# Third attention and its norm taken tile by tile, and the last gating cut in three: an eight-layer gated transformer block on 8 cores

### Which function is being tuned?

```python
def _L3_xattn_ref(texto, imagen, Wq, bq, Wk, bk, Wv, bv):
    q, k, v = texto @ Wq + bq, imagen @ Wk + bk, imagen @ Wv + bv      # 256 x 128 each
    attn = softmax(einsum('bqd,bkd->bqk', q, k) / sqrt(128), axis=-1)   # 256 x 256
    return einsum('bqk,bkd->bqd', attn, v)

def _L3_ffn_ref(x, router, experts_gate, experts_up, experts_down, shared_gate, shared_up, shared_down):
    shared_out = (silu(x @ shared_gate) * (x @ shared_up)) @ shared_down
    topk_probs, topk_idx = top_k(softmax(x @ router, axis=-1), 2)       # 2 of 8 experts
    coef = sum(one_hot(topk_idx, 8) * topk_probs[..., None], axis=2)
    gate = einsum('th,ehd->etd', x, experts_gate)                       # d = 64
    up = einsum('th,ehd->etd', x, experts_up)
    expert_out = einsum('etd,edh->eth', silu(gate) * up, experts_down)
    return einsum('eth,te->th', expert_out, coef) + shared_out

x = x + tanh(g_xattn[3]) * _L3_xattn_ref(_layernorm(x), ctx, ...)
x = x + tanh(g_ffn[3]) * _L3_ffn_ref(_layernorm(x), ...)
```

### What was edited?

The third attention gets a new order of steps. Before: both softmaxes, both turns, the load of the Silu table, both output products, both additions with their statistics, then both centrings and both norms. After: softmax 0, turn 0, softmax 1, output product 0, turn 1, table load, output product 1; then addition, statistics, centring and norm of tile 0, and the same of tile 1. The last gating of tile 1 is cut in parts of 256, 128 and 128 columns in place of 256 and 256, each with its own turn (a bank of its own), its own eviction and its own wait in the down product; tile 0 keeps two halves. Of the multiplications of zeros, four ahead of the turn of a3 tile 0 go; four ahead of turn_p3 0 become two ahead of turn_p3 1; five ahead of the turn of f3 tile 0 become four ahead of that of tile 1; three ahead of the turn of f2 tile 1 become two.

```diff
--- before.py
+++ after.py
@@ -114,19 +114,25 @@
 NC = NJ // 2
 NI = NC * TT
 
+GATED3 = [[(0, E // 2), (E // 2, E // 2)], [(0, E // 2), (E // 2, E // 4), (3 * E // 4, E // 4)]]
+
+
+def gated3_no(j, part):
+
+    return sum(len(parts) for parts in GATED3[:j]) + part
+
+
+def f3T_no(j, part):
+
+    return gated3_no(j, part) + j + 1
+
+
 QUERY_TILES = [(0, 1), (1, 1), (2, 2), (4, 2), (6, 2)]
 
 
 def order_of_steps():
     def turn(name):
         return [("turn", (name, j)) for j in range(TT)]
-
-    def added(name, norm):
-
-        return [s for j in range(TT) for s in ((name, j), ("stats", (norm, j)))]
-
-    def normed(name):
-        return [("center", (name, j)) for j in range(TT)] + [("norm", (name, j)) for j in range(TT)] + turn(name)
 
     weight_op = [0]
 
@@ -178,10 +184,11 @@
     o += [("gateup2", 1), ("abs_h", 0), ("m3", 0), ("bias3", 0), ("quant_h", (1, 0, QH_SCALED)), ("abs_h", 1), ("exp_table", 1)]
     o += [("quant_h", (0, QH_SCALED, QH_OPS)), ("quant_h", (1, QH_SCALED, QH_OPS))] + both("gate2") + [s for j in range(TT) for s in (("turn_h", j), ("down2", j))]
     o += [s for j in range(TT) for s in (("add_down2", j), ("stats", ("a3", j)), ("center", ("a3", j)), ("norm", ("a3", j)))]
-    o += [s for j in range(TT) for s in (("turn", ("a3", j)), ("s3", j))] + both("p3") + both("turn_p3") + [("silu_table", 1)] + both("weight3") + both("out3") + added("add_out3", "f3")
-    o += normed("f3") + [("logits3", 0), ("gate_up3", 0), ("route", "3"), ("shared3", 0), ("ff3", 0), ("gate_up3", 1), ("shared3", 1)]
+    o += [s for j in range(TT) for s in (("turn", ("a3", j)), ("s3", j))] + [("p3", 0), ("turn_p3", 0), ("p3", 1), ("out3", 0), ("turn_p3", 1), ("silu_table", 1)]
+    o += both("weight3") + [("out3", 1)] + [s for j in range(TT) for s in (("add_out3", j), ("stats", ("f3", j)), ("center", ("f3", j)), ("norm", ("f3", j)))]
+    o += turn("f3") + [("logits3", 0), ("gate_up3", 0), ("route", "3"), ("shared3", 0), ("ff3", 0), ("gate_up3", 1), ("shared3", 1)]
     o += [("gates3", 0), ("gated3", 0), ("ff3", 1), ("turn_f3", (0, 0)), ("turn_f3", (0, 1)), ("turn_f3", (0, 2)), ("gates3", 1), ("gated3", 1), ("turn_f3", (1, 0))]
-    o += [("down3", 0), ("turn_f3", (1, 1)), ("turn_f3", (1, 2)), ("down3", 1)] + both("add_down3")
+    o += [("down3", 0), ("turn_f3", (1, 1)), ("turn_f3", (1, 2)), ("turn_f3", (1, 3)), ("down3", 1)] + both("add_down3")
     return o
 
 
@@ -265,7 +272,7 @@
         return [(("sh3", k), ("shared3", k + 1)), (("g3", k), ("silu3", k + 1)), (("u3", k), ("u3_used", k + 1))]
     if step == "turn_f3":
         j, part = k
-        return [(("turn_f3", k), ("f3T_ready", 3 * j + part + 1))]
+        return [(("turn_f3", k), ("f3T_ready", f3T_no(j, part)))]
     if step == "down3":
         return [(("down3", k), ("x_final", k + 1))]
     return []
@@ -323,8 +330,8 @@
         FILL_NO[_tile] = _filled[_tile[0]]
 
 
-FILLERS = {("turn", ("f2", 0)): [(3, None, 0)], ("turn", ("f2", 1)): [(3, None, 0)], ("turn_h", 0): [(7, "u2_used", TT), (7, "fp4_scaled", 2 * TT)], ("turn", ("a3", 0)): [(4, None, 0)],
-            ("turn_p3", 0): [(4, None, 0)], ("turn", ("f3", 0)): [(5, None, 0)], ("logits3", 0): [(2, None, 0)], ("turn_f3", (0, 0)): [(2, None, 0)]}
+FILLERS = {("turn", ("f2", 0)): [(3, None, 0)], ("turn", ("f2", 1)): [(2, None, 0)], ("turn_h", 0): [(7, "u2_used", TT), (7, "fp4_scaled", 2 * TT)],
+            ("turn_p3", 1): [(2, None, 0)], ("turn", ("f3", 1)): [(4, None, 0)], ("logits3", 0): [(2, None, 0)], ("turn_f3", (0, 0)): [(2, None, 0)]}
 
 
 def flamingo_core(nc, dram, out):
@@ -466,7 +473,8 @@
 
             if part == 0:
                 return NE3, D
-            return (part - 1) * NE3 // 2, NE3 // 2
+            first, n = GATED3[j][part - 1]
+            return first * I3, n * I3
 
         def some(t, u, n):
             return t[:, u, :] if n == 1 else t[:, u:u + n, :]
@@ -1152,8 +1160,8 @@
                     after(routed)
                     dve.wait_ge(EV["u3_used"], k + 1)
                     e3 = AF[:, k, 0:NE3].rearrange("p (e d) -> p e d", e=E)
-                    for h in (slice(0, E // 2), slice(E // 2, E)):
-                        n = h.stop - h.start
+                    for first, n in GATED3[k]:
+                        h = slice(first, first + n)
                         V.tensor_tensor(e3[:, h, :], e3[:, h, :], G[:, k, h].unsqueeze(2).broadcast_to([P, n, I3]), ALU.mult).then_inc(EV["gated3"], 1)
                 if step == "add_down3":
                     add_to_x(("down3", k), 3, 1, "x_final")
@@ -1463,14 +1471,15 @@
                         pe.wait_ge(EV["shared3"], j + 1)
                         turned(("turn_f3", k), [AF[:, j, NE3:N3]])
                     else:
-                        pe.wait_ge(EV["gated3"], 2 * j + part)
+                        pe.wait_ge(EV["gated3"], gated3_no(j, part))
                         c, n = f3_part(j, part)
                         turned(("turn_f3", k), [AF[:, j, i:i + P] for i in range(c, c + n, P)])
                 if step == "down3":
                     b = until_free("down3", k)[:, 0:D]
                     order = [K3 - 1] + list(range(K3 - 1))
                     for i in order:
-                        pe.wait_ge(EV["f3T_ready"], 3 * k + (1 if i == K3 - 1 else 2 if i < (K3 - 1) // 2 else 3))
+                        part = 0 if i == K3 - 1 else next(p for p, (first, n) in enumerate(GATED3[k], 1) if first * I3 <= i * P < (first + n) * I3)
+                        pe.wait_ge(EV["f3T_ready"], f3T_no(k, part))
                         o = AT["L3d"][0] + i * P
                         z = mm(b, col(A3F[:, k, :], i), STAGE[:, o:o + P], start=i == order[0], stop=i == order[-1])
                     fill(z, "down3", k)
```

### Where does the old version spend its time?

One profiled execution on the slowest core, in us unless ns is written; L12 is line 12 of the kernel. 1 busy time (PEld: TensorE's weight loads), 2 busy tenths in 40 slices (PEclk: granted clock), 3 DMA queues, 4 the chain that ended last, 5 costly groups with the idle time before them and its releaser, 6 DMA issues.

```text
span 127.1 us, 2776 instructions; the slowest of 8 cores (125.5 to 127.1 us)
## 1 busy us (share of the span) xinstructions
PE 98.8 (78%) x985; PEld 75.8 (60%) x985; DVE 102.9 (81%) x330; ACT 79.5 (63%) x178; POOL 16.5 (13%) x42
## 2 busy tenths in 40 slices
PE   0062880559699999999997977979888978788992
PEld 0041540427399999999765867969764436354481
DVE  3476779988799999996677889999888995767871
ACT  4238849176579866492389799998373571373550
POOL 6242001102210000000300000000012002204900
PEclk9999999999999999999999999999999999999999
DMA  6799999999300000000000000000000000000001
GB/s 94 142 265 284 307 317 343 332 300 345 156 0 0 0 5 0 0 0 8 0 0 0 5 0 5 0 5 0 0 5 3 0 0 0 3 0 0 5 0 41
DMA packets 3281, 9.44 MB, mean 74 GB/s; under 512 B 500, under 2 KB 1268, under 8 KB 3268
## 3 DMA queue, kind: packets, MB, share of 16 engines
q1 hardware_dynamic: 3268, 9.26, 24.7%
HBM read 9.13 MB, written 0.13 MB: 73 GB/s over the span
## 4 chain that ended last, share of the span: by engine, by line
PE 49%; DVE 30%; issue 7%; ACT 7%; DMA 3%; POOL 1%; SPq 0%; DVEq 0%; ACTq 0%
PE bank L1325 9%; PE bank L1182 6%; PE bank L1196 5%; PE bank L1184 5%; PE bank L1183 5%; DVE experts L1083 3%; DMA ctx_turned<-ctx_turned_dram 3%; DVE experts L1087 3%; PE bank L1335 3%; PE bank L1362 2%; PE bank L1206 2%; PE bank L1475 2%; PE bank L1390 2%; DVE weights_lo L912 2%; PE bank L1346 2%
## 5 line engine op out<-in xcount | busy, mean ns | idle before, releaser
L657 ACT ACTIVATE hidden<-bank,vectors 128x256 f32<-128x256 f32 x32 | 12.3, 483 | 5.9 <-PE bank L1184 5.9
L1196 PE MATMUL bank<-identity,normed 128*128 128x128 f32 x14 | 4.2, 344 | 11.4 <-DVE normed L902 11.0
L1325 PE MATMUL bank<-experts,hidden 128*128 128x128 f32 x96 | 12.4, 279 | 0.0
L1325 PEld LDWEIGHTS bank<-experts,hidden 128*128 128x128 f32 x96 | 11.7, 192 | 0.1
L550 POOL TENSOR_TENSOR tail_rstd<-tail_var_eps,minus_half 128x2 f32<-128x2 f32 x6 | 4.1, 697 | 49.7 <-DVE tail_var_eps L873 49.7
L1196 PEld LDWEIGHTS bank<-identity,normed 128*128 128x128 f32 x14 | 2.1, 152 | 13.7 <-issue 6.8
L1087 DVE TENSOR_TENSOR experts<-experts 128x1024 f16<-128x1024 f32 (+1 forms) x9 | 9.7, 1099 | 0.6 <-ACT experts L688 0.6
L1206 PE MATMUL bank<-zeros 128*128 128x512 f16 x37 | 9.5, 379 | 0.2 <-DVE fp_hidden L804 0.2
L1182 PE MATMUL bank<-qT_hi,experts_in_hi 128*128 128x256 f16 x32 | 8.7, 273 | 0.7 <-DVE qT_lo L761 0.7
L681 ACT ACTIVATE experts<-bank 128x512 f32<-128x512 f32 x16 | 8.7, 601 | 0.3 <-PE bank L1362 0.2
L1183 PE MATMUL bank<-qT_hi,experts_in_lo 128*128 128x256 f16 x32 | 8.7, 273 | 0.0
(11 more groups left out here) (275 smaller groups left out, 315.4 us busy)
## 6 DMA issues: line engine op xcount, KB each, us to landing
experts<-experts_dram SPq DMA_DIRECT2D x8, 512.0 KB, 13.3
weights_stage<-weights_dram SPq DMA_DIRECT2D x3, 512.0 KB, 8.3
weights_stage<-weights_dram SPq DMA_DIRECT2D x1, 832.0 KB, 19.2
weights_stage<-weights_dram SPq DMA_DIRECT2D x1, 640.0 KB, 19.0
fp_weight_rows<-fp_rows_dram SPq DMA_DIRECT2D x1, 576.0 KB, 17.5
weights_stage<-weights_dram SPq DMA_DIRECT2D x1, 424.0 KB, 5.7
weights_stage<-weights_dram SPq DMA_DIRECT2D x1, 196.0 KB, 18.4
bias_rows<-bias_rows_dram SPq DMA_DIRECT2D x1, 131.2 KB
```

Source lines behind the costliest of these rows:

```text
L657: z = a.activation(HF[:, k % NH, i * T:(i + 1) * T], b[:, i * T:(i + 1) * T], ACT.Gelu, bias=VEC[:, m:m + 1], scale=1.0)
L1196: i = nc.tensor.transpose(b[0:rows, n * P:(n + 1) * P], src, IDENT[:, :])
L1325: mm(col(b, j), HF[:, u, h:h + P], w2(k, m), start=m == 0, stop=False)
```

### How long did it take before?

| what | value |
| --- | --- |
| median of 3 runs | 128.81 us (128.35 to 129.13) |
| the profiled execution, its own time | 128.84 us |
| its span, slowest core (core 6) | 127.1 us |
| spans of the eight cores | 125.5 to 127.1 us |
| busy: TensorE, VectorE, ScalarE, GpSimd | 78%, 81%, 63%, 13% |
| granted TensorE clock | 1.000 on cores 0 to 3 and 6, 0.946 on cores 4, 5 and 7 |
| multiplications of zeros, whole span | 37, 9.5 us |

### What was predicted before the run?

A chain of short steps between TensorE, ScalarE and VectorE was taken to bound the kernel, tile 1 setting the end. The a3 gain was taken back at the softmaxes; the sum, about 0.4 us off 128.81, gave 128.4 us, between 127.7 and 129.3.

### Faster or slower?

Run time went up by 1.5%.

The changed kernel takes 130.84 us (median of 5 runs, 129.87 to 130.93) against 128.61 us (median of 5, 128.35 to 129.13). The ratio is 1.0149, 95% interval 1.0100 to 1.0198: slower, by 1.9 us at the ratio's centre. The medians differ by 2.2 us; they are over all executions, while the ratios leave out those in which one die ran over 1% longer than the other at a lower clock (here one of 130.86 us) or which took over 1.5% more than the fastest of their kernel. The prediction was 128.4 us, 127.7 to 129.3, with a chance of 0.15 on slower.

What follows compares the result with a forecast made beforehand.

Steps and rivals of the forecast that it cites:

- the strongest way to the other side: Dense products behind the turns: fewer multiplications of zeros lower the granted clock, part of the layer doubles, about 130.0 us; slower 0.15.
- additions and centrings tile by tile: Third attention: tile 1's centring no longer behind tile 0's, its addition perhaps earlier; together 0.3 to 0.4 us less.
- The a3 turn of tile 1: Third attention's a3 norm: without the four multiplications of zeros that pushed tile 0 back, about 0.2 us goes.
- The turn of the second softmax: Third attention, tile 1: held by output product 0 and two multiplications of zeros; no earlier, or up to 0.25 us later.
- The finer gating: End of the last layer: TensorE bounds the ten down matmuls, so gating in smaller parts gains 0 to 0.1 us.

### Why was the prediction wrong?

The step that failed is the clock. The sum that gave 128.4 us held it at full everywhere and put the loss of seven of the thirteen multiplications of zeros around these turns at nothing; a fall of the clock stood only as the strongest way to the other side, with a chance of 0.15 on slower. The fall came in every execution, and it cost the fallen cores of the profiled one 2.0 us. Another step, the gain from taking the additions and centrings tile by tile, also failed: 0.3 to 0.4 us was forecast and nothing came.

**The cause.** The change takes away seven of the thirteen multiplications of zeros around the turns of the third attention and of its norm, and one of three at an earlier turn. Without them TensorE's granted clock falls on 24 of 40 core spans in five executions. The trace shows where for five of them: it falls to 0.50 (1.2 GHz) in the third attention. Each of the five runs so for 6.8 us, four from about 110.4 to 117.2 us and one a microsecond earlier, and needs 20.07 to 20.20 us from the centring of the a3 norm to the last addition, where the three cores at full clock need 18.12: 2.0 us more. The time is that of the slowest of eight cores, and in each of the five executions at least three cores fell and the slowest core was one of them. With the old counts and places put back into the changed kernel no core fell in ten executions, and it took 128.49 us in place of 130.84; with the new counts and places alone in the kernel before it took 130.56 us, and 16 of 32 core spans fell. So the counts and places of these multiplications are the cause, and the new order is not.

**Where the prediction looked.** It took the danger to lie in the dense products of the last layer. The clock fell 7 us ahead of them, among short turns and waits, and was back when they ran: the 512-column products take 0.38 us in the fallen core as in the full one. In the six microseconds ahead of the fall on core 5 TensorE is busy for 3.62 us, at a clock of 1.00:

```profile
core 5: us, PE busy (x) PEld busy (x) DVE busy (x) ACT busy (x) POOL busy (x), PEclk, DMA share, GB/s
104.40:110.40 6.00, 3.62 (x19) 1.95 (x16) 4.01 (x15) 1.93 (x6) 1.39 (x2) 1.00 0.01 1
```

In the same stretch of the chain on core 0 of the kernel before it is busy for 4.64 us, and VectorE for 4.01 us in both:

```profile
core 0: us, PE busy (x) PEld busy (x) DVE busy (x) ACT busy (x) POOL busy (x), PEclk, DMA share, GB/s
104.60:110.60 6.00, 4.64 (x26) 2.78 (x24) 4.01 (x14) 1.65 (x5) 1.40 (x2) 1.00 0.00 1
```

Eight multiplications of zeros lie in this stretch before the change, at 106.39 and 109.62 us, and none after it: the first two come at 111.59 us, when the clock has fallen.

The price that the prediction gave for a fall was also too low, 130.0 us against 130.84, though of the right kind.

**Which of the removed ones.** With only the four ahead of the a3 turn taken from the kernel before, 5 of 72 core spans fell; with only these four put back into the changed kernel, 8 of 32; with only the four ahead of the first softmax turn put back in place of two ahead of the second, 4 of 64. No single place holds the clock alone. These counts point to the softmax turns as the ones that weigh most, but they come from few executions on two chips. The places at the two other turns were not varied by themselves: one multiplication fewer at about 95 us, and four in place of five at the turns of the last norm. In the profile of the changed kernel these four come after the clock has fallen. But with the new counts and places in the kernel before, two of its four fallen cores fell only at about 113.3 and 114.1 us, where those five had stood.

**Why some cores escape.** Cores 0 and 5 of one execution do the same steps with the same lengths up to 110 us (TensorE is busy for 3.59 us of core 0 in the stretch in which it is busy for 3.62 on core 5), and one falls where the other does not. So the kernel's own work up to there does not settle which core falls. The Trainium skill, page "TensorE: Matmul & The Clock Gate", section "What's actually happening", states that the window in which the chip looks at TensorE's activity is free-running and does not start with the kernel. By that, the same gaps can fall into one window on one core and into two on the next; the two cores agree with it, and no run here shows a window. The same section of the Trainium skill states that only two clock ratios occur, half and full; the stretches here agree, 0.50 and 1.00, with values between only where a stretch holds both.

**The gains, at full clock.** These can be judged on the cores that did not fall, core 0 of both kernels, each time counted from the centring of tile 0.

- The a3 turn of tile 1 was to come 0.2 us earlier: it came at 2.53 us in place of 2.68, so 0.15. Right.
- The turn of the second softmax was to come no earlier, or up to 0.25 us later, behind output product 0 and two multiplications of zeros: 6.00 us in place of 5.69, so 0.31 later. Right in kind, a little low. The two were priced at 0.43 us, half of 0.86 us for four; the trace shows 1.03 us for a group of four and 0.59 us for this group of two.
- The additions and centrings tile by tile were to give 0.3 to 0.4 us. This term was wrong. The addition of tile 1 came 0.07 us later (7.67 us in place of 7.60): it no longer waits for tile 0's statistics, but for its own output product (VectorE idle for 0.49 us), which the later turn had pushed back. From it to the first router product of tile 1 it took 2.30 us in place of 2.33, so 0.03 less. The two centrings as a pair had held tile 1 up by hardly anything. Tile 0's starts while tile 1's statistics are still being aggregated, and from the end of that aggregation to the end of tile 1's centring it is 0.37 us in the pair and 0.32 us alone, 0.05 us where about 0.2 was counted.
- The finer gating was to give 0 to 0.1 us: 2.59 us from the last gating to the last addition in place of 2.58, and 2.59 with that part alone in the kernel before. Right: the ten down matmuls run without a gap for 1.50 us (1.46 before) and bound the end.

The sum at full clock is +0.04 us where 0.4 less was forecast. So even with the clock held the change would not have been faster; with it held by the old table it measured 0.3% slower, 0.18 us of which lies between the centring and the last addition.

### What carries over to other kernels?

Multiplications of zeros in the waits of a chain are part of its timing: before removing some, price the clock as the first outcome and not as the tail, above all where the time is that of the slowest of eight cores. With four ahead of the first softmax turn in place of two ahead of the second, a fall on 4 of 64 core spans made four of eight executions take 129.02 to 129.66 us, where the others took 128.31 to 128.78. Look at the granted clock of every core in stretches of a few microseconds; cores at full clock stand beside fallen ones, and a busier TensorE with fewer instructions is the sign. Where two tiles' short steps are paired, measure from the last input to the first use before counting the partner's steps as a wait: pairs that overlap give nothing back.

### What did the runs show of the hardware?

- On core 5 the clock fell to 0.50 after six microseconds in which TensorE was busy for 3.62 us and its waits were 0.16 to 0.58 us each, so no long pause is needed for a fall. After it two turns took 0.63 us in place of 0.38, four output products 1.22 in place of 0.71, and two multiplications of zeros 1.06 in place of 0.59. The clock stayed down for 6.8 us on the five cores of the changed kernel and for 3.4 to 10.2 us in the other profiled runs in which it fell.
- Fallen and full cores stand side by side in one execution, on both dies, and the cores that fall change from one execution to the next.
- A fall between 12 and 40 us (clock 0.70 from 20 to 40 us on core 4 of the kernel before) cost nothing: that core's span is 125.9 us, and 126.2 us is that of core 0, which stays at 1.00. It lies in the part in which the weights are loaded (DMA share 0.67 in that stretch, 0.01 from 40 to 92 us).
- Evictions of 256, 128 and 128 columns took 0.72 us together on ScalarE, as two of 256 did.
